# Subject tables of a four-layer kernel: fold only the gate columns ahead, split the main columns in each batch

### What is the reference?

```python
W = weight[subject_id]                      # 8 subjects, 256 x 256
y = einsum('bnh,boh->bno', x, W) + bias[subject_id][:, None, :]
x = x + y
scores = tanh(x @ W1 + b1) @ v              # W1 is 256 x 64
p = softmax(where(mask, scores, NEG), axis=-1)
x = x + (p @ x) / cnt
```

### What does the change do?

*Tables.* Only the gate columns are made ahead. SP loads the weights, into five buffers instead of two, five tables in step -2 and three in step 0. VectorE joins each table's gate columns into one tile `lw3`, which SP stores once, at the start of step 2. Each batch then loads the subject's transposed weight as it came and the gate columns into `lwf` (SP, at the head of step t; in step 2 at the old place), GpSimd adds the identity, ScalarE makes the high half and GpSimd the low half of `lwp`.

*First maxima.* In step -1 the odd pairs' products for maxima go to ST0 and ST1, and a pair waits only for the pair before last. The order of TensorE's list in the step changes; the output bias moves into PV and behind pair 6.

*First splits.* VectorE splits the queries and keys of batch 0 into `aT` and `x1T`, not used yet, in place of GpSimd's queries into `qp` and its own keys into `kp`. ScalarE issues both key stacks of batch 0 one after the other, SP those of batch 1.

*Other.* Wq is split ahead of the mask, Wv and Wo in step -1. The two biases with Wk are one product of two columns. The inputs x, xsT, the weights, the tables and the masks are laid out by partition, so that each row of a load is 2 or 4 KB where it was 1 KB.

```diff
-        lwn = [yn[:, :, :], y[:, :, :]]
-        lcat = [x3[:, :, :], obb[:, :, :, :].rearrange("p i c s -> p (i c s)")[:, 0:NC2 * NX].rearrange(
...
+        lwn = [yn[:, :, :], y[:, :, :], msc, pe3, p3T]
+        NLN = len(lwn)
+        lw3 = obb[:, :, :, :].rearrange("p i c s -> p (i c s)").rearrange("p (j c n) -> p j c n", j=SUBJ, c=NC2)
...
             eng.wait_ge(sem("ksplit"), done(b))
+            low = x1T if isinstance(b, int) and b == 0 else kp
...
@@ SP, stack_q @@
+                if isinstance(b, int) and b == 1:
+                    sp.wait_ge(sem("sn_ready"), 1 + UNITS // 2 * half)
+                low = aT if isinstance(b, int) and b == 0 else qp
...
+            def fold_load(j):
+                if j >= NLN:
+                    sp.wait_ge(fold, j - NLN + 1)
+                sp.dma_start(lwn[j % NLN], lw[j]).then_inc(ld_ln[j % NLN], 16)
...
+                def linear_load(su):
+                    sp.wait_ge(sem("lwlo"), done(t - 3))
+                    sp.dma_start(lwf[:, :, 0:D], lwT[su]).then_inc(sem("ld_lw"), 16)
+                    sp.dma_start(lwf[:, :, D:NX], lw3_d[su]).then_inc(sem("ld_lw"), 16)
...
                     stack_q(1, 0, 0)
-                    sp.wait_ge(btabd, 1)
-                    sp.dma_start(lbs_d, btab).then_inc(lbsaved, 16)
+                    for j in range(NLN):
+                        fold_load(j)
...
+                if isinstance(t, int) and t == 2:
+                    sp.wait_ge(cat, SUBJ)
+                    sp.dma_start(lw3_d.rearrange("j p c n -> p j (c n)"),
+                                 lw3.rearrange("p j c n -> p j (c n)")).then_inc(lw3saved, 16)
+                if on["F"] and not (isinstance(t, int) and t == 2):
+                    su = which(1, t - 2, SUBJ - 1)
+                    linear_load(su)
                 if on["B"] and not (isinstance(t, int) and t == -1):
                     stack_q(1, t + 1, odd)
...
                     if isinstance(t, int) and t == 2:
-                        sp.wait_ge(lsaved[0], 16 * SUBJ // 2)
-                        sp.wait_ge(lsaved[1], 16 * SUBJ // 2)
+                        su = which(1, t - 2, SUBJ - 1)
+                        sp.wait_ge(lw3saved, 16)
+                        sp.wait_ge(btabd, 1)
+                        sp.dma_start(lbs_d, btab).then_inc(lbsaved, 16)
+                        linear_load(su)
                         sp.wait_ge(lbsaved, 16)
-                    sp.wait_ge(sem("lin"), done(t - 3, 2))
-                    sp.dma_start(lwp[:].rearrange("p a b n -> p (a b n)").bitcast(F32), lws_d[su]).then_inc(sem("ld_lw"), 16)
...
+                if isinstance(t, int) and t == 0:
+                    fold_load(NLN)
                 if on["A"]:
                     stack_q(0, t + 2, par)
...
+                if isinstance(t, int) and t == 0:
+                    fold_load(NLN + 1)
+                    fold_load(NLN + 2)
@@ TensorE @@
-            for n, w, col in ((0, "q", 4), (2, "k", 6), (4, "k", 4)):
+            for w, col, n in (("q", 0, 1), ("k", 2, 2)):
...
+                    opening = isinstance(t, int) and t == -1
+                    rows_to = ST if opening and pair % 2 else SN
                     if on["B"]:
-                        pe.wait_ge(sem("maxed"), before(t + 1, 2 * pair))
+                        pe.wait_ge(sem("maxed"), max(0, 2 * pair - 2) if opening else before(t + 1, 2 * pair))
...
                     own_keys()
                     queries()
+                    pe.wait_ge(sem("ones"), 64)
+                    scores(0)
+                    scores(1)
+                    keys_()
+                    scores(2)
+                    scores(3)
+                    own_scores()
                     free("v")
                     pe.wait_ge(sem("w_v"), 2)
                     values("v", xs[odd], W["v"])
-                    keys_()
-                    output_bias()
-                    pe.wait_ge(sem("ones"), 64)
-                    scores(0)
...
                     scores(5)
+                    free("vs")
+                    values("vs", ss[odd], W["v"])
                     scores(6)
+                    output_bias()
                     scores(7)
-                    pe.wait_ge(btabd, 1)
@@ GpSimd, behind att @@
+                if on["F"]:
+                    pool.wait_ge(sem("ld_lw"), done(t - 2, 32))
+                    for c in range(NC2):
+                        nc.gpsimd.tensor_tensor(lwf[:, c, c * P:c * P + P], lwf[:, c, c * P:c * P + P], ident[:],
+                                                ALU.add).then_inc(sem("eyed"), 1)
                 if on["A"]:
                     pool.wait_ge(sem("qf"), done(t + 2))
-                    pool.wait_ge(sem("stack0"), done(t + 1, SK))
-                    pool.wait_ge(sem("stack1"), done(t + 1, SK))
+                    if not (isinstance(t, int) and t == -1):
+                        pool.wait_ge(sem("stack0"), done(t + 1, SK))
+                        pool.wait_ge(sem("stack1"), done(t + 1, SK))
@@ GpSimd, behind tv @@
-                diagonal(3)
+                if on["F"]:
+                    pool.wait_ge(sem("lwhi"), done(t - 2))
+                    pool.wait_ge(sem("lin"), done(t - 3, 2))
+                    lo(lwp[:, 1], lwf[:], lwp[:, 0]).then_inc(sem("lwlo"), 1)
@@ ScalarE, behind keys_out, ahead of unit(8) @@
+                if on["F"]:
+                    act.wait_ge(sem("ld_lw"), done(t - 2, 32))
+                    act.wait_ge(sem("eyed"), done(t - 2, 2))
+                    act.wait_ge(sem("lin"), done(t - 3, 2))
+                    copy(lwp[:, 0], lwf[:]).then_inc(sem("lwhi"), 1)
@@ VectorE @@
+            split("q")
             dve.wait_ge(sem("ld_kid"), 32)
...
-                                            in_=SN[s % 2][:].rearrange("p (h k) -> p h k", h=2),
+                                            in_=(ST if isinstance(t, int) and t == -1 and s // 2 % 2 else SN)[s % 2][:].rearrange("p (h k) -> p h k", h=2),
...
-                    nc.vector.tensor_tensor(m[:, :, D:NX], bank[name][:, 0:2 * A1].rearrange("p (c n) -> p c n", c=NC2),
+                    nc.vector.tensor_tensor(lw3[:, j], bank[name][:, 0:2 * A1].rearrange("p (c n) -> p c n", c=NC2),
                                             w3s, ALU.add).then_inc(cat, 1)
...
+                    nc.vector.tensor_copy(aT[0][:], qf[:]).then_inc(sem("qhi"), 1)
+                    dve.wait_ge(sem("qhi"), 1)
+                    nc.vector.tensor_tensor(aT[1][:], qf[:], aT[0][:].bitcast(F32), ALU.subtract).then_inc(sem("qsplit"), 1)
```

More of the change, by code:

```diff
@@ L220, in block4 @@
         bank = {n: (M + [PV])[k] for _, n, _, k in PIECES}
[L222 removed]
+        lw3_d = nc.dram_tensor("lw3", [SUBJ, P, NC2, A1], F32, kind="Internal").ap()
         lbs_d = nc.dram_tensor("lbs", [SUBJ, NX], F32, kind="Internal").ap()
         mrow_d = nc.dram_tensor("mrows", [B + 1, S], F32, kind="Internal").ap()
[L226 to L232 removed]
+        xsT3 = xsT
+        x4, o4 = x, out.rearrange("b (c p) n -> b p c n", p=P)
+        pm3 = pmask_d
+        ld_ln = [sem(f"ld_ln{i}") for i in range(NLN)]
         fold = sem("fold")
         cat = sem("cat")
[L235 to L238 removed]
+        lw3saved = sem("lw3saved")
         saved = sem("saved")
@@ L548, in queries @@
                     free("q")
+                    if isinstance(t, int) and t == 0:
+                        pe.wait_ge(btabd, 1)
                     pe.wait_ge(sem("shi"), done(t + 2))
@@ L730, in step @@
                 odd = 1 - par
-                def diagonal(j):
-                    if not folding(t):
-                        return
-                    j += 4 * t
-                    m = lcat[j % 2]
-                    pool.wait_ge(ld_lc[j % 2], 16 * (j // 2 + 1))
-                    for c in range(NC2):
-                        nc.gpsimd.tensor_tensor(m[:, c, c * P:c * P + P], m[:, c, c * P:c * P + P], ident[:],
-                                                ALU.add).then_inc(eyec, 1)
                 def queries_low():
@@ L770, in step @@
                     lo(xs[par][1][:], xin[par], xs[par][0][:]).then_inc(sem("xsplit"), 1)
-                diagonal(1)
                 if on["F"]:
@@ L798, in step @@
                     lo(kp[1][:], kf[:], kp[0][:]).then_inc(sem("ksplit"), 1)
-                diagonal(2)
                 if on["F"]:
@@ L1004, in step @@
                     other_high()
-                if isinstance(t, int) and 1 <= t < 3:
-                    fold_store(4 * t - 1)
-                    fold_load(4 * t + 1)
                 if on["F"]:
@@ L1017, in step @@
                 unit(5)
-                if folding(t):
-                    fold_high(4 * t)
                 if on["A"]:
@@ L1245, in step @@
                     products()
-                    output_bias()
-                    unit(0)
-                    unit(1)
+                    split("v")
+                    split("o")
+                    for c in range(NC2):
```

(17 more changed lines are left out.)

145 lines of the change are left out of this document (35 added, 110 removed).

### What did one profiled run look like?

One profiled execution on the slowest core, in us unless ns is written; L12 is line 12 of the kernel. 1 busy time (PEld: TensorE's weight loads), 2 busy tenths in 40 slices (PEclk: granted clock), 3 DMA queues, 4 the chain that ended last, 5 costly groups with the idle time before them and its releaser, 6 DMA issues. The chain is left out here.

```text
span 1000.0 us, 27758 instructions
## 1 busy us (share of the span) xinstructions
PE 939.9 (94%) x8672; PEld 779.0 (78%) x8672; DVE 689.6 (69%) x1547; ACT 644.9 (64%) x1417; POOL 542.6 (54%) x693
## 2 busy tenths in 40 slices
PE   6678799999999999999999999999999999999864
PEld 6457578888888888888888888888888888887553
DVE  5545367877777777777777777777777777777442
ACT  2245467777766777777766777677776677766631
POOL 4233366656555566665655555665565556554441
PEclk9688799999999999999999999999999999999977
DMA  4446345445444445544544344554454444442320
GB/s 154 133 160 226 130 155 164 155 149 165 140 141 127 136 137 162 163 147 152 163 139 135 128 135 141 162 162 147 152 162 137 131 133 133 148 143 95 103 99 32
DMA packets 120601, 141.85 MB, mean 142 GB/s; under 512 B 10581, under 2 KB 111334, under 8 KB 120550
## 3 DMA queue, kind: packets, MB, share of 16 engines
q1 hardware_dynamic: 113062, 129.91, 40.8%
q10 hardware_dynamic: 7488, 11.30, 3.4%
HBM read 76.63 MB, written 13.68 MB: 90 GB/s over the span
## 5 line engine op out<-in xcount | busy, mean ns | idle before, releaser
L1161 DVE TENSOR_REDUCE mx<-SN 128x2 f32<-128x512 f32 x512 | 329.3, 685 | 99.9 <-PE SN L486 99.9
L901 ACT ACTIVATE pt<-ST 128x512 f32<-128x512 f32 x512 | 276.6, 594 | 99.4 <-PE ST L482 97.7
L482 PE MATMUL ST<-qst,kst 64*128 64x256 f32 x1024 | 189.9, 308 | 7.7 <-DVE mx L1161 4.9
L486 PE MATMUL SN<-kst,qst 63*128 63x256 f32 x1024 | 190.2, 311 | 6.9 <-DVE mx L1161 6.9
L482 PEld LDWEIGHTS ST<-qst,kst 64*128 64x128 f32 x1024 | 137.6, 188 | 56.9 <-issue 27.6
L486 PEld LDWEIGHTS SN<-kst,qst 63*128 63x128 f32 x1024 | 137.3, 191 | 9.0 <-DVE mx L1161 7.0
L463 PE MATMUL PV<-pt,vaug 128*32 128x256 f32 x2048 | 128.1, 392 | 0.0
L726 POOL TENSOR_TENSOR ss<-xsin,ss 128x512 fp32r<-128x512 f32 x32 | 41.2, 1288 | 122.7 <-ACT ss L854 122.1
L463 PEld LDWEIGHTS PV<-pt,vaug 128*32 128x32 f32 x2048 | 61.3, 112 | 47.3 <-ACT pt L901 6.4
L726 POOL TENSOR_TENSOR x2T<-x2f,x2T 128x512 fp32r<-128x512 f32 x32 | 41.1, 1285 | 98.8 <-ACT x2T L854 98.8
L389 PE MATMUL M<-lwp,x2T 128*128 128x320 f32 x384 | 69.2, 316 | 1.0 <-DVE ob L1352 1.0
(11 more groups left out here) (135 smaller groups left out, 2016.3 us busy)
## 6 DMA issues: line engine op xcount, KB each, us to landing
qst<-qp SPq DMA_DIRECT2D x192, 128.0 KB
kst<-kp SPq DMA_DIRECT2D x183, 128.0 KB
lwp<-lws SPq DMA_DIRECT2D x32, 640.0 KB, 6.1
xsin<-in_xsT SPq DMA_DIRECT2D x31, 512.0 KB, 3.4
adw<-in_wad SPq DMA_DIRECT2D x32, 322.5 KB, 3.7
pm<-in_pmask SPq DMA_DIRECT2D x32, 257.0 KB, 2.7
xr<-in_x SPq DMA_DIRECT2D x32, 256.0 KB, 3.9
out<-ob SPq DMA_DIRECT2D x32, 256.0 KB, 2.1
```

The source lines that it names most:

```text
L482: keys = nc.tensor.matmul(ST[e][:, half * S:half * S + S], kst[par][lo_:lo_ + MROW + 1, pair, half * P:half * P + P], qst[par][lo_:lo_ + M ...
L486: rows_ = nc.tensor.matmul(SN[e][:, half * S:half * S + S], qst[odd][hi_:hi_ + MROW, pair, half * P:half * P + P], kst[odd][hi_:hi_ + MROW ...
L901: nc.scalar.activation(pt[:, g, :, j, :], ST[s % 2][:].rearrange("p (h q) -> p h q", h=2), ACT.Exp, scale=SCALE).then_inc(sem("exp_done"), 1)
L1161: nc.vector.tensor_reduce(out=mx[odd][:, :, 8 * (s // 8) + PH * (1 - s % 2) + s // 2 % PH], in_=SN[s % 2][:].rearrange("p (h k) -> p h k", ...
```

### What were the times without the change?

| what | us |
|---|---|
| median of 3 runs (999.35 to 1001.9) | 1001.62 |
| profiled execution | 1001.78 |
| its span, first to last instruction | 1000.0 |
| TensorE busy | 939.9 |
| VectorE, ScalarE, GpSimd busy | 689.6, 644.9, 542.6 |

### What was predicted before the run?

TensorE's own work was taken to bound the steady steps, with time to be had ahead of 119 us. From 1001.78 us, -8.9 - 12.8 - 12.5 + 2.3 + 0 + 1.0 = -30.9 gave 970.9 us, range 963 to 984.

### What happened to the run time?

Change in run time: -2.6%.

The changed kernel takes 975.55 us (median of four runs, 972.16 to 976.38) against 1001.43 of the kernel before beside it: a ratio of 0.974, with a 95% interval of 0.971 to 0.977. The forecast was 970.9, in a range of 963 to 984. The profiled execution took 975.89 us, its span 974.1.

A forecast was written before the change was run, and what follows sets the result against it.

The forecast's parts named there:

- The opening: Steps -2 and -1: fewer bias products and no waits for maxima start step 0 at 35.8 instead of 44.70, -8.9 us.
- Step 0: Load waits go (7.2 us), clock comes back (6.5), first pair waits 0.9 longer: -12.8 us, to 22.0.
- The first rival: Start's waits only partly replaced, SP's one queue in order, clock need not come up at once: 979 us; chance 0.17.
- Step 1: Load waits (6.7 us), first pair's wait (1.6) and clock (4.4) come back, less 0.2: -12.5 us, to 26.9.
- Step 2: Gate columns' store and two-part load delay GpSimd's diagonal and ScalarE's copy, and so TensorE: +2.3 us, bounds 0 and +5.
- Steps 3 to 30: Steady steps (forecast as 3 to 31): added ScalarE and GpSimd work covered by slack, nothing; bounds 0 and +6 us.
- the second rival: Steady steps: ScalarE's 0.74 us uses up the slack, 0.3 us in each of 29 steps, 980 us; chance 0.07.
- The tail: Last three steps, chains over all engines, can each lose part of 0.74 + 0.9 us: +1.0 us, bounds 0 and +3.
- Late waits at the start: Opening and steps 0 and 1: waits only partly replaced, loads standing behind stacks in SP's queue, 979 us; chance 0.17.
- Every step pays: Steady steps: ScalarE's added copy exceeds its slack, 0.3 us in each of 29 steps, 980 us; chance 0.07.
- GpSimd holding VectorE: Steady steps: GpSimd's added 2.5 us slow VectorE, 1.5 us in each of 29 steps, 1014 us; chance 0.04.
- That the change does not do what it says: Steps 0 and 1: table loads stay late, gaps stay, only the opening gains, 996 us or no change; chance 0.02.

The follow-up runs named there:

- experiment 3: Changed kernel with one set of PSUM banks for all the opening's maxima: 980.62 us; separately, with the old TensorE order and both sets: 974.27 us.
- experiment 5: Changed kernel with the sixth fold table asked for in step 1 instead of step 0: 980.38 us.
- experiment 8: Changed kernel with ScalarE's weights copy made twice per step from the third on: 983.11 us; separately, with GpSimd's subtraction made twice: 971.97 us.
- experiment 1: The changed kernel run again with no edit: five times from 970.87 to 977.01 us, profiled execution 972.62 us.
- experiment 7: Changed kernel with ScalarE's copy of the 128x640 weights behind the two masked exponentials instead of ahead, in every step: 974.05 us.
- experiment 10: Changed kernel with step 2's early load, packed opening, later weights copy, GpSimd's memset behind VectorE's cast, keys' bias products behind first queries: 967.57 us.
- experiment 9: Changed kernel with GpSimd's second large opening memset waiting until VectorE has cast the query weights: 972.32 us.

### Why the forecast held, and where it was off

By its own steps, for the profiled execution (975.89 against 970.9, 5.0 us over):

- **The opening, -8.9 forecast, -10.8 measured**, just past the bound of full clock (-10.5). The mechanism was right: between the pairs 0.28 us is left of the 6.9, and experiment 3 charges it to the banks. The step that was mis-sized: 16.6 us of TensorE's work were carried over as they stood, at the mean clock of the old stretch, 0.68; the new stretch was granted 1.00, and from the queries of batch 1 on holds 12.58 us, 4.0 less. The bounds were too narrow by the same row: 0.68 of 16.6 is 11.3, so full clock had to be worth up to 5.3 us, not 1.6. Against that, the queries start 0.5 us later than forecast, and TensorE waits 2.9 us where 1.3 were forecast (0.88, whose releaser the profile does not show, 0.28, 0.30 and 1.46). So that the term is off by 1.9 us only is in part luck. "VectorE is not the limit" held: behind the fourth pair it waits for TensorE, and the 1.46 us before step 0 are the last pair's reductions, the forecast's 1.3.
- **Step 0, -12.8 forecast, -8.7 measured.** The waits for loads are gone as said. The term that missed is the clock, 6.5 us to come back, of which 4.06 did not in this execution. The step that failed is in the forecast's own terms: it left a wait of 1.3 us ahead of step 0 and made one in it 0.9 us longer, counted their length, and put no clock on them; behind just these two gaps, 1.46 and 1.09 us, the clock fell. Where the fall did not happen, in five variants, the step took 22.01 to 22.04 us, against 22.0 forecast. The first rival has a clock that need not come up at once, but in the opening; there it was at full from the queries of batch 1 on, and that a fall would come later, and not in every execution, nothing in the forecast says.
- **Step 1, -12.5 forecast, -12.3 measured**, gaps, maxima and clock. Experiment 5 puts one wait back and gets 6.1 us, of which 3.4 is the wait; its 2.6 of clock are in proportion more than the 4.4 that the forecast took beside 8.3 us of waits.
- **Step 2, +2.3 forecast, +2.76 measured**, for the reason given. Two misses of opposite sign stand behind it: SyncE asked at 9.6 us into the step, not 11.1, but GpSimd reached the diagonal 15.1 us in, not 14.3, since the gate part landed 4.6 us after its issue and the main columns 3.5 after theirs. By the page cited in the forecast (the Trainium skill, DMA: Bandwidth & Descriptors, Specifications) a transfer below 512 bytes does not run at line rate. This case does not test it: over all 32 steps the median is 2.6 us for the gate part and 3.1 for the main columns, which have four times its bytes. In step 2 the adapter's 322.5 KB and the residual's 256 KB, asked for within the 3 us before, took 4.3 and 4.7 us as well, so what else was on the queues is the likelier cause.
- **Steps 3 to 30, 0 forecast, +0.2 measured.** Both covers were right in size: GpSimd's wait fell from 98.8 to 51.7 us, 1.5 a step, and experiment 8 finds 0.2 us left of ScalarE's slack, as forecast by chance. This was nearer to the edge than the chance of 0.07 for the second rival says: 0.2 us more on ScalarE and each step pays. The step before the last, the last of this stretch, holds the fall that experiment 1 shows (27.93 us; 27.9 before, at half clock for a piece as well).
- **The tail, +1.0 forecast, +3.0 measured.** Mis-sized, in two parts. The term was a part of 0.74 + 0.9 us; where the last steps are chains, the copy ahead of the masked exponentials costs more than its own length, 2.2 to 2.6 us (experiment 7). With the last products at full clock in both, the tail is 76.41 us in experiment 1's profile and 74.47 before, 1.9 more. The other 1.0 is the clock, which the forecast left out of this term: the last products with the weights ran at half (3.57 us) in the profiled execution, at full (2.03) in that of experiment 1, whose tail is 1.0 us shorter.

The misses add to 5.1 us: +4.1 and +2.0 for step 0 and the tail, +0.5, +0.2 and +0.2, and -1.9 for the opening. Of the signs that the forecast named, the first pair of step 0 came 2 us ahead of its time, those of steps 1 to 3 some 2 us behind, and "the clock at full from some 25 us on" failed. The 964 to 978 that its bounds are said to give is no sum of them: as they stand they add up to 965 and 994.

**The rivals.** Late waits at the start: not seen, apart from the clock. Every step pays: refuted at this load, with 0.2 us to spare. GpSimd holding VectorE: refuted for the reductions, which read PSUM; seen in the opening on some operations within SBUF. That the change does not do what it says: refuted.

### What carries over to other kernels?

A wait of TensorE that was followed by half clock cost nearly twice its length (3.4 us of wait, 6.1 of time in experiment 5), so taking one out can give as much, and a gap of 1 to 1.5 us left there can give part of that back, in some executions and not in others: look at several before a term is put down to the edit. What fits in an engine's idle time in the steady state is still paid where the steady state ends, so the place of a new instruction in its queue is chosen by the drain and the start, not by the steady step. And a wait that is moved takes along what is queued behind it on its engine; experiment 10 forgot that for one split, and TensorE waited 1.1 us.

### What did the runs show of the hardware?

- VectorE's cast of a 128x512 tile in SBUF took 2.42 to 2.62 us where a GpSimd operation ran beside it, in eleven profiles, and 0.62 and 0.66 in the two where GpSimd's memset had to wait for it; alone, the same cast takes 0.43. It is not slowed in proportion: it ends about 0.3 us after GpSimd's large operations end, late or early, as if it had stood still until then. It depends on the operation: VectorE's subtraction of two SBUF tiles took its usual 0.69 us beside the same memset (at 6.51 us in experiment 9), and 1.65 beside a subtraction of GpSimd's (from 19.80 us; GpSimd's from 19.45). By the Trainium skill, Trainium Architecture — The Big Picture, What this means for kernel authors, the port pair that the two share is an exclusive lock and not a split of bandwidth; the cast agrees.
- The reductions that read PSUM ran at 628 to 696 ns whether GpSimd worked 272 or 296 of 400 us.
- The same kernel, with the same gaps of 0.45 and 0.61 us at the same places, runs the step before the last in 26.39 us at a granted clock of 1.00 or in 27.93 at 0.94. Kernels that are the same up to step 2 run step 0 in 22.01 or in 26.07 us behind the same gaps.
